# A two-layer graph kernel on one core: the runtime loop over the batches becomes eight written-out steps with constant waits

## The chip, the cores and the metric

The kernel runs on one core of a Trainium2 chip. The metric is the device time of one execution in microseconds (us), median of three runs. Engines in the text: PE (TensorE, matrix products and transposes), DVE (VectorE), ACT (ScalarE), POOL (GpSimd) and SP (SyncE, which here only issues the DMAs). Each engine runs its own instruction stream; they meet at semaphores.

## What is computed

For each of 8 batches there is a node table x (2048 nodes by 64 channels) and a dense 2048 by 2048 matrix adj. Two graph layers follow one another, all in float32:

```
h  = relu(layernorm(x))                                # layer 0
K  = 0.5 * (adj + adj^T) * sigmoid(U U^T)
d  = rsqrt(max(rowsum(K), 1e-12))
x  = x + w_scale * (d[:,None] * K * d[None,:]) @ h
h  = relu(layernorm(x)) @ W                            # layer 1
e  = f_src[:,None] + f_dst[None,:]                     # from leaky_relu(h) and a
dj = 0.8 * adj + 0.2 * e
A  = softmax(where(dj > 0, dj, -1e12), axis=1)
x  = x + relu(A @ h)
```

## The kernel before

Nodes are cut into 16 tiles of 128 rows. The gate sigmoid(U U^T) is made once and stays in SBUF. The program is a software pipeline over the batches, written by hand for each engine. A prologue makes layer 0 of batch 0, and then step b (b = 0 to 7) runs layer 1 of batch b and, between its instructions, layer 0 of batch b+1. A step has slots j = 1 to 15, one for each tile of layer 1 after tile 0 (tile 0's logits are made at the end of the step ahead).

In slot j the engines do, for layer 1 of batch b: DVE makes the logits of tile j (`logits`, L495, 128x2048, two SBUF inputs) and masks tile j-1 in four chunks of 512 (`masked`, L505); ACT makes the exponentials between them (L707) and the weighed rows (L718); PE multiplies them with the adjacency tile (`gather_row`, L924). For layer 0 of batch b+1 a table, ROWS_AT, puts one or two tile rows r into each of the slots 1 to 9: POOL adds the pairs adj and adj^T (`sum_unit`, L313), DVE multiplies by the gate and sums (`k_unit`, L456, two SBUF inputs) and finishes the degree (`degree`, L467 and L470), POOL takes its power -0.5 (`invert_degree`, L322), ACT scales the rows (L633) and copies transposed blocks (`left_row`, L623), PE transposes (L828) and multiplies (L849). Slots 10 to 15 hold the end of layer 0 and the next layer norm, and POOL's sums ahead for batch b+2 (SUMS_AHEAD_AT, slots 8 to 15 and the end of the step).

Semaphores count up over the whole run, so a wait in step b is on a number that grows with b. On every engine steps 0 to 5 are one runtime loop (`Fori(0, BATCH - 2)`), in which such a number is worked out in a register (rows named REGISTER_ALU or a bare ISA in the order of instructions, ahead of the waiting instruction). Steps 6 and 7, which have less to prefetch, follow the loop, written out, with constants. The place where the loop turns is called the seam here: on DVE it lies behind the masks and the variance (L484, L486) that end a step, and ahead of L495 for tile 1.

POOL's `move_x1` (L383) copies the finished layer-0 result to x1 in slot 2. Inside the loop it waits on POOL's own count of pair sums, in the written-out steps on its own count of outputs.

Of the kernel before, what the change touches and what calls it, by code (L numbers as in the profile page):

```python
# [23 lines left out]
BATCH, NODES, CH, RANK = 8, 2048, 64, 16  # L24
# [10 lines left out]
UNITS = [(r, c, min(c + UNIT, TILES)) for r in range(TILES) for c in range(r, TILES, UNIT)]  # L35
# [32 lines left out]
W_OUT = W_NAT + 2  # L68
W_STEP = W_OUT + 2
# [24 lines left out]

def work_base(b):

    return W_GATES if isinstance(b, int) and b == 0 else W_GATES + W_OUT + W_STEP * (b - 1)


def gnn_program(nc, x, pairs, adj_t, u_t, consts, out):  # L100
    with ExitStack() as ctx:  # L101
# [53 lines left out]
        s_sum = sem("pairs_summed")  # L155
# [62 lines left out]
        @block.sync  # L218
        def _(sp):
            def load_pair(b, n):  # L220
                sp.dma_start(pair[n % PAIR_SLOTS][:, 0:PAIR_AT[n + 1] - PAIR_AT[n]],
                             pairs[b, :, PAIR_AT[n]:PAIR_AT[n + 1]]).then_inc(s_pair[n % PAIR_SLOTS], 16)

            def load_pairs_behind(b, units, last):

                for n in units:
                    if n + PAIR_SLOTS < len(UNITS):
                        sp.wait_ge(s_sum, len(UNITS) * b + n + 1)
                        load_pair(b, n + PAIR_SLOTS)
                    elif not last:  # L230
                        sp.wait_ge(s_sum, len(UNITS) * b + n + 1)
                        load_pair(b + 1, n + PAIR_SLOTS - len(UNITS))

            def load_adjt(b, j):
                sp.dma_start(adjt[j % ADJT_SLOTS][:, :], adj_t[b, j, :, :]).then_inc(s_adjt[j % ADJT_SLOTS], 16)

            def load_adjt_behind(b, j, last):

                nxt = j + ADJT_SLOTS
                if nxt < TILES:  # L240
                    sp.wait_ge(s_mm1, TILES * b + j + 1)
                    load_adjt(b, nxt)
                elif not last:
                    sp.wait_ge(s_mm1, TILES * b + j + 1)
                    load_adjt(b + 1, nxt - TILES)

            def load_x(b):
                sp.dma_start(x_in[:, :], x[b, :, :]).then_inc(s_x, 16)

            def step(b, l0, more):  # L250
                for j in range(1, TILES):
                    if l0:
                        load_pairs_behind(b + 1, [n for r in ROWS_AT.get(j, []) for n in SUM_IN.get(r, [])], not more)
                    if j >= 2:
                        load_adjt_behind(b, j - 2, not l0)
                    if more:
                        load_pairs_behind(b + 2, SUMS_AHEAD_AT.get(j, []), False)
                    if j == J_CENTER and more:
                        sp.wait_ge(s_x1, b + 2)
                        load_x(b + 2)  # L260
                load_adjt_behind(b, TILES - 2, not l0)
                if more:
                    load_pairs_behind(b + 2, SUMS_AHEAD_END[:1], False)
                if l0:
                    load_adjt_behind(b, TILES - 1, False)
                if more:
                    load_pairs_behind(b + 2, SUMS_AHEAD_END[1:], False)
                sp.wait_ge(s_out, b + 1)
                sp.dma_start(out[b, :, :], left[:, AGG_T:AGG_T + ROW]).then_inc(s_stored, 16)

            load_pair(0, 0)
            sp.wait_ge(s_zero, 1)
            sp.dma_start(u_sb, u_t[:, :]).then_inc(s_u, 16)
            load_x(0)
            for n in range(1, PAIR_SLOTS):
                load_pair(0, n)
            sp.dma_start(cst[:, :], consts[:, :]).then_inc(s_cst, 16)
            load_pairs_behind(0, range(len(UNITS)), False)
            load_pairs_behind(1, UNITS_OF[0], False)
            for j in range(ADJT_SLOTS):  # L280
                load_adjt(0, j)
            sp.wait_ge(s_x1, 1)
            load_x(1)
            load_pairs_behind(1, range(len(UNITS_OF[0]), AHEAD), False)
            with sp.Fori(0, BATCH - 2) as b:
                step(b, True, True)
            step(BATCH - 2, True, False)
            step(BATCH - 1, False, False)
            sp.wait_ge(s_stored, 16 * (BATCH + 1))


# [1 line left out]
        def _(pool):  # L293
            def sum_unit(b, n):

                r, c0, c1 = UNITS[n]
                first = n == UNITS_OF[r][0]
                again = not (isinstance(b, int) and b == 0)
                if r >= UNIT:

                    if r == UNIT:
                        pool.wait_ge(s_filled, work_base(b) + TURN_AT[UNIT])
                    pool.wait_ge(s_mm0, TILES * b + r - UNIT + 1)
                elif r == 0 and first and again:

                    pool.wait_ge(s_filled, work_base(b - 1) + TURN_AT[TILES])
                    pool.wait_ge(s_mm0, TILES * b - 3)
                elif r == 5 and first and again:
                    pool.wait_ge(s_mm0, TILES * b)
                pool.wait_ge(s_pair[n % PAIR_SLOTS], 16 * (len(UNITS) // PAIR_SLOTS * b + n // PAIR_SLOTS + 1))  # L310
                at, w = K_AT[r] + (c0 - r) * P, (c1 - c0) * P
                p = pair[n % PAIR_SLOTS]
                nc.gpsimd.tensor_tensor(k_rows[:, at:at + w], p[:, 0:w], p[:, w:2 * w], ALU.add).then_inc(s_sum, 1)  # L313
# [62 lines left out]

            def move_x1(b):

                if isinstance(b, int):
                    pool.wait_ge(s_out, b)  # L380
                else:
                    pool.wait_ge(s_sum, len(UNITS) * (b + 1) + SUM_IN[4][-1] + 1)
                nc.gpsimd.tensor_tensor(x1[:, :], x1_next, one[:, 0:1].to_broadcast([P, ROW]),  # L383
                                        ALU.mult).then_inc(s_x1m, 1)

# [50 lines left out]
            sum_row(1, 4)  # L436
            normalize(2)
            sum_unit(1, AHEAD - 1)
            with pool.Fori(0, BATCH - 2) as b:
                step(b, True, True)  # L440
            step(BATCH - 2, True, False)
            step(BATCH - 1, False, False)


        @block.vector
        def _(dve):
            def k_unit(b, n):

                r, c0, c1 = UNITS[n]
                dve.wait_ge(s_sum, len(UNITS) * b + n + 1)  # L450
                if isinstance(b, int) and b == 0:
                    dve.wait_ge(s_drained, GATE_TURNS_BY[r])
                at, w = (c0 - r) * P, (c1 - c0) * P
                col = 6 * r + (1 if r >= UNIT or c0 > r else 0)
                k = k_rows[:, K_AT[r] + at:K_AT[r] + at + w]
                nc.vector.tensor_tensor_reduce(k, k,  # L456
                                               gate[:, GATE_AT[r] + at:GATE_AT[r] + at + w],
                                               0.5, 0.0, ALU.mult, ALU.add,
                                               deg_part[:, col:col + 1]).then_inc(s_k, 1)
# [139 lines left out]
            variance(2)  # L599
            masked(0, 0, (0, 1))  # L600
            make_k(1, [1])
            with dve.Fori(0, BATCH - 2) as b:
                step(b, True, True)
            step(BATCH - 2, True, False)
            step(BATCH - 1, False, False)


        @block.scalar
        def _(act):
            def left_row(b, r, turns):  # L610

                base = work_base(b) + TURN_AT[r]
                if r == 3 and not (isinstance(b, int) and b == 0):

                    act.wait_ge(s_stored, 16 * b)
                if r == 5 and not (isinstance(b, int) and b == 0):
                    act.wait_ge(s_x1m, b)
                for g in range(TURNS[r])[turns]:
                    w = (min(4 * g + 4, r) - 4 * g) * P
# [59 lines left out]

            def src_out(b, turns):  # L680

                if not (isinstance(b, int) and b == 0):
                    act.wait_ge(s_t, TILES * b)
                row = src_row[:, :].rearrange("p (q two n) -> p two q n", two=2, n=P)
                for k in turns:
# [4 lines left out]

            def dst_out(b):

                if not (isinstance(b, int) and b == 0):
                    act.wait_ge(s_p, CHUNKS * TILES * b)
                for m in range(2):
                    act.wait_ge(s_filled, work_base(b) + W_DST + m + 1)
# [108 lines left out]
            exponentials(0, 0, (0, 1))  # L805
            exponentials(0, 0, (2, 3))
            hidden_out(0)
            with act.Fori(0, BATCH - 2) as b:
                step(b, True, True)
            step(BATCH - 2, True, False)  # L810
            step(BATCH - 1, False, False)


        @block.tensor
        def _(pe):
# [15 lines left out]
            def multiply_row(b, r, chunks):  # L831

                pe.wait_ge(s_scaled, TILES * b + r + 1)
                if r == 0 and not (isinstance(b, int) and b == 0):
                    pe.wait_ge(s_agg, b)
                for q in chunks:
                    lo, hi = q * CHUNK, (q + 1) * CHUNK
# [142 lines left out]
            hidden_t(0)  # L980
            src_and_dst(0)
            hidden_nodes(0)
            with pe.Fori(0, BATCH - 2) as b:
                step(b, True, True)
            step(BATCH - 2, True, False)
            step(BATCH - 1, False, False)


# [28 lines left out]
```

## Time and profile before

| what | value |
|---|---|
| runs | 1290.06, 1292.84, 1289.6 us; median 1290.06 |
| profiled execution | span 1287.3 us from first to last instruction |
| what the profile records beside the span | no time of its own for the profiled execution; the median lies 2.8 us above the span |
| busy share | DVE 86%, PE 68%, POOL 64%, ACT 52% |
| instructions in the trace | 16602 |
| mean granted TensorE clock | 0.844 |

The busy share is the part of the span in which an engine has an instruction in work. An instruction that has started counts as busy to its end, also where it runs longer beside another engine's work. Register operations, branches and semaphore waits do not.

### The profile page before, as it was taken

How to read it: one execution, taken by the hardware profiler on the slowest of the kernel's cores; microseconds unless marked ns; L12 is line 12 of the kernel's file. 1: busy time of each engine (PE TensorE's matmuls, PEld its weight loads, DVE VectorE, ACT ScalarE, POOL GpSimd, SP SyncE). 2: the span in 40 equal slices, each digit the busy share in tenths (PEclk: the TensorE clock that was granted, in tenths of full speed). 3: DMA queues.
4: the chain of work that ended last, by engine and by line, in shares of the span. 5: the costliest groups of instructions: out<-in, count | busy, mean ns of one | idle time of the engine just before them, and what ended most of it. 6: DMA issues, size and time to landing. Idle time of an engine off the chain costs nothing. (4 is left out here: it accounts for less than half of the span.)

```text
span 1287.3 us, 16602 instructions
## 1 busy us (share of the span) xinstructions
PE 874.8 (68%) x3888; PEld 371.5 (29%) x3888; DVE 1106.8 (86%) x2386; ACT 672.4 (52%) x1546; POOL 825.8 (64%) x454
## 2 busy tenths in 40 slices
PE   7792579465885578655795658856687468957554
PEld 3341234132331224212341323313243123413111
DVE  4624898998989899898989989898998999897994
ACT  5351357552674447553485536654376444855553
POOL 5959865678657766667656786577675877632002
PEclk9896799687995889877997879959898779969667
DMA  6857467755586556665567555866557746443550
GB/s 221 287 169 304 154 227 278 287 211 222 172 340 222 212 204 244 262 249 205 208 262 284 202 229 199 314 224 245 205 207 268 280 171 246 163 163 131 202 189 34
DMA packets 48647, 286.31 MB, mean 222 GB/s; under 512 B 5408, under 2 KB 7584, under 8 KB 21920
## 3 DMA queue, kind: packets, MB, share of 16 engines
q1 hardware_dynamic: 48560, 285.50, 60.1%
q14 instruction: 75, 0.61, 0.1%
q8 instruction: 12, 0.20, 0.1%
HBM read 281.28 MB, written 4.19 MB: 222 GB/s over the span
## 5 line engine op out<-in xcount | busy, mean ns | idle before, releaser
L707 ACT ACTIVATE exps<-adjt,low 128x512 f32<-128x512 f32 x512 | 337.8, 688 | 174.9 <-DVE adjt L505 174.7
L313 POOL TENSOR_TENSOR k_rows<-pair 128x1024 f32<-128x1024 f32 (+1 forms) x192 | 370.9, 1941 | 27.7 <-PE work L828 19.9
L924 PE MATMUL acc<-adjt,weighed 128*64 128x512 f32 x1024 | 302.2, 724 | 119.4 <-ACT weighed L718 119.2
L505 DVE SCALAR_TENSOR_TENSOR adjt<-adjt,dst,exps 128x512 f32<-128x512 f32 x512 | 361.6, 743 | 19.8 <-ACT exps L707 15.5
L495 DVE CUSTOM_DVE_ANT_0 adjt<-adjt,src_row 128x2048 f32<-128x2048 f32 x128 | 335.8, 2623 | 38.1 <-issue 23.0
L322 POOL TENSOR_TENSOR deg_inv<-deg,minus_half 128x1 f32<-128x1 f32 x128 | 189.7, 1483 | 169.1 <-DVE deg L470 169.0
L456 DVE CUSTOM_DVE_ANT_0 k_rows<-k_rows,gate 128x1024 f32<-128x1024 f32 (+1 forms) x192 | 260.5, 1380 | 29.6 <-POOL k_rows L313 24.8
L849 PE MATMUL acc<-k_rows,scaled 128*64 128x512 f32 (+3 forms) x640 | 184.2, 585 | 50.8 <-ACT scaled L633 50.8
L849 PE MATMUL acc<-left,scaled 128*64 128x512 f32 (+3 forms) x576 | 159.0, 540 | 39.6 <-ACT scaled L633 39.5
L623 ACT ACTIVATE left<-work 128x512 f32<-128x512 f32 (+3 forms) x288 | 147.6, 517 | 45.5 <-PE work L828 34.7
L828 PE MATMUL work<-cst,k_rows 128*128 128x128 f32 x960 | 147.4, 288 | 24.8 <-ACT left L623 11.1
L924 PEld LDWEIGHTS acc<-adjt,weighed 128*64 128x64 f32 x1024 | 74.2, 158 | 277.3 <-ACT weighed L718 167.7
L828 PEld LDWEIGHTS work<-cst,k_rows 128*128 128x128 f32 x960 | 104.7, 143 | 156.2 <-issue 87.7
L633 ACT ACTIVATE scaled<-x_norm,deg_inv 128x64 f32<-128x64 f32 x128 | 44.4, 347 | 178.5 <-POOL deg_inv L322 175.8
L360 POOL TENSOR_TENSOR hidden<-hidden,flag 128x1024 f32<-128x1024 f32 x8 | 18.5, 2308 | 140.6 <-ACT weighed L718 140.6
L849 PEld LDWEIGHTS acc<-k_rows,scaled 128*64 128x64 f32 x640 | 62.6, 145 | 90.4 <-ACT scaled L633 53.5
L351 POOL TENSOR_TENSOR ln_var<-ln_var,minus_half 128x16 f32<-128x16 f32 x16 | 48.6, 3039 | 43.9 <-DVE ln_var L486 43.1
L718 ACT ACTIVATE weighed<-hidden,total_inv 128x64 f32<-128x64 f32 x128 | 43.7, 342 | 61.9 <-DVE total_inv L518 61.9
L849 PEld LDWEIGHTS acc<-left,scaled 128*64 128x64 f32 x576 | 40.2, 136 | 105.8 <-ACT scaled L633 65.4
L883 PE MATMUL work<-cst,x_norm 128*128 128x128 f32 x64 | 15.7, 427 | 62.7 <-POOL x_norm L353 62.7
L899 PE MATMUL work<-left,cst 128*128 128x512 f32 x64 | 38.1, 750 | 27.8 <-DVE left L524 27.8
L623 ACT ACTIVATION_READ_ACCUMULATOR left<-work 128x1 f32 x288 | 56.9, 198 | 0.0
(63 smaller groups left out, 815.9 us busy)
## 6 DMA issues: line engine op xcount, KB each, us to landing
adjt<-adj_t SPq DMA_DIRECT2D x128, 1024.0 KB, 5.1
pair<-adj_pairs SPq DMA_DIRECT2D x80, 1024.0 KB, 5.2
pair<-adj_pairs SPq DMA_DIRECT2D x16, 896.0 KB, 5.0
pair<-adj_pairs SPq DMA_DIRECT2D x16, 768.0 KB, 6.1
pair<-adj_pairs SPq DMA_DIRECT2D x16, 640.0 KB, 4.0
pair<-adj_pairs SPq DMA_DIRECT2D x16, 512.0 KB, 3.7
pair<-adj_pairs SPq DMA_DIRECT2D x16, 384.0 KB, 3.3
x_in<-x_rows SPq DMA_DIRECT2D x8, 512.0 KB, 6.5
```

The costliest lines, as they stand in the source:

```text
L313: nc.gpsimd.tensor_tensor(k_rows[:, at:at + w], p[:, 0:w], p[:, w:2 * w], ALU.add).then_inc(s_sum, 1)
L322: nc.gpsimd.tensor_tensor(deg_inv[:, r:r + 1], deg[:, r:r + 1], minus_half[:, r:r + 1], ALU.pow).then_inc(s_deg, 1)
L351: nc.gpsimd.tensor_tensor(ln_var[:, :], ln_var[:, :], minus_half[:, :], ALU.pow).then_inc(s_rstd, 1)
L456: nc.vector.tensor_tensor_reduce(k, k, gate[:, GATE_AT[r] + at:GATE_AT[r] + at + w], 0.5, 0.0, ALU.mult, ALU.add, deg_part[:, col:col + 1] ...
L495: nc.vector.tensor_tensor_reduce(a, a, src_row[:, :], -0.8, 3.0e38, ALU.add, ALU.min, low[:, j:j + 1]).then_inc(s_t, 1)
L505: nc.vector.scalar_tensor_tensor(a, a, dst[:, j:j + 1], exps[:, (q % 2) * CHUNK:(q % 2 + 1) * CHUNK], ALU.is_lt, ALU.mult, part_sum[:, 4 * ...
L623: nc.scalar.activation(left[:, at:at + w], bank(k)[:, 0:w], ACT.Identity, accum_out=deg_part[:, 6 * r + 2 + g:6 * r + 3 + g]).then_inc(s_d ...
L633: nc.scalar.activation(scaled[r % 2][:, :], x_norm[:, r * CH:(r + 1) * CH], ACT.Relu, scale=deg_inv[:, r:r + 1]).then_inc(s_scaled, 1)
L707: nc.scalar.activation(exps[:, (q % 2) * CHUNK:(q % 2 + 1) * CHUNK], adjt[j % ADJT_SLOTS][:, q * CHUNK:(q + 1) * CHUNK], ACT.Exp, bias=low ...
L828: t = pe.transpose(bank(k)[:, (c % 4) * P:(c % 4 + 1) * P], k_rows[:, at:at + P], ident)
L849: m = pe.matmul(acc[:, a - lo:z - lo], lw, rhs, start=(r == 0), stop=(r == TILES - 1 and n == len(parts) - 1))
L924: m = pe.matmul(chunk_of(acc1, q), weighed[j % 2][:, :], adjt[j % ADJT_SLOTS][:, q * CHUNK:(q + 1) * CHUNK], start=(j == 0), stop=False)
```

## The change

The three lines that stood for the steps on each of the five engines, a runtime loop of six and two calls behind it, become one Python loop over all eight steps, which is unrolled when the program is built. With b a Python number everywhere, each wait is on a constant, and the tests `isinstance(b, int)` go. Nothing is reordered and no transfer is added. `move_x1` takes the form that only the written-out steps had.

```
-    return W_GATES if isinstance(b, int) and b == 0 else W_GATES + W_OUT + W_STEP * (b - 1)
+    return W_GATES if b == 0 else W_GATES + W_OUT + W_STEP * (b - 1)
...
             def move_x1(b):
 
-                if isinstance(b, int):
+                if b > 0:
                     pool.wait_ge(s_out, b)
-                else:
-                    pool.wait_ge(s_sum, len(UNITS) * (b + 1) + SUM_IN[4][-1] + 1)
                 nc.gpsimd.tensor_tensor(x1[:, :], x1_next, one[:, 0:1].to_broadcast([P, ROW]),
                                         ALU.mult).then_inc(s_x1m, 1)
...
-            with dve.Fori(0, BATCH - 2) as b:
-                step(b, True, True)
-            step(BATCH - 2, True, False)
-            step(BATCH - 1, False, False)
+            for b in range(BATCH):
+                step(b, b + 1 < BATCH, b + 2 < BATCH)
```

The last piece stands in the same form for SP, POOL, ACT and PE.

First place: DVE around the seam. In the kernel before, the end of the loop's body, from the last gate products of the step to the turn of the loop; the branch leads back to the row of L495 for tile 1 at the loop's head, which reads like the last row here, the one of step 6.

```order
L450 REGISTER_ALU
L456 ISA k_rows,deg_part<-k_rows,gate 128x1024 [waits pairs_summed]
L456 ISA deg_part 128x1
L450 REGISTER_ALU
L456 ISA k_rows,deg_part<-k_rows,gate 128x896 [waits pairs_summed]
L456 ISA deg_part 128x1
L484 TENSOR_REDUCE ln_var<-left 128x16 [waits ln_squared]
L486 TENSOR_SCALAR ln_var<-ln_var 128x16 [waits ln_squares_summed]
L602 REGISTER_ALU
L602 COMPARE_AND_BRANCH
L495 ISA adjt1,low<-adjt1,src_row 128x2048 [waits adjt_loaded1]
```

The same place after the change, between steps 0 and 1; the seams up to step 6 read alike (DVE's lines are numbered six lower).

```order
L450 ISA k_rows,deg_part<-k_rows,gate 128x1024 [waits pairs_summed]
L450 ISA deg_part 128x1
L450 ISA k_rows,deg_part<-k_rows,gate 128x896 [waits pairs_summed]
L450 ISA deg_part 128x1
L478 TENSOR_REDUCE ln_var<-left 128x16 [waits ln_squared]
L480 TENSOR_SCALAR ln_var<-ln_var 128x16 [waits ln_squares_summed]
L489 ISA adjt1,low<-adjt1,src_row 128x2048 [waits adjt_loaded1]
```

The register row and the branch are gone, and tile 1's logits stand right behind the variance.

Second place: DVE in slot 4, from the end of slot 3 to the logits of tile 4 (`adjt0`). The two rows of `deg` are `degree` for row 5, on which POOL's `invert_degree` waits. In the kernel before:

```order
L513 TENSOR_SCALAR summed,total_sum<-part_sum 128x4 [waits masked_chunks_made]
L518 RECIPROCAL total_inv<-total_sum 128x1 [waits totals_summed]
L464 REGISTER_ALU
L467 TENSOR_REDUCE deg<-deg_part 128x1 [waits k_units_made,work_drained]
L469 REGISTER_ALU
L470 TENSOR_SCALAR deg<-deg 128x1 [waits degrees_summed]
L490 ISA
L495 ISA adjt0,low<-adjt0,src_row 128x2048 [waits adjt_loaded0]
```

After the change:

```order
L507 TENSOR_SCALAR summed,total_sum<-part_sum 128x4 [waits masked_chunks_made]
L512 RECIPROCAL total_inv<-total_sum 128x1 [waits totals_summed]
L461 TENSOR_REDUCE deg<-deg_part 128x1 [waits k_units_made,work_drained]
L464 TENSOR_SCALAR deg<-deg 128x1 [waits degrees_summed]
L489 ISA adjt0,low<-adjt0,src_row 128x2048 [waits adjt_loaded0]
```

Three register rows are gone; of these the bare ISA stood between the degree and the logits. Slots 8 and 12 and the next step's tile 0 use the same buffer and had the same row.

## Rows read from the trace of the kernel before

**Rows 1.** Page: busy us (share of the span) and instructions of each engine.
```profile
PE 874.8 (68%) x3888; PEld 371.5 (29%) x3888; DVE 1106.8 (86%) x2386; ACT 672.4 (52%) x1546; POOL 825.8 (64%) x454
```

**Rows 2.** DVE's waits from 275 to 1033.3: us in total, times, longest.
```profile
DVE adjt L495 <- issue: 22.7, 5, 4.7
```

**Rows 3.** DVE's wait of that kind from 1033.4 to the end.
```profile
DVE adjt L495 <- issue: 0.3, 1, 0.3
```

**Rows 4.** Timeline at a loop turn: start, us, engine; ACT, POOL, DVE.
```profile
600.76 0.28 ACT L623 ACTIVATE left<-work 128x128 f32<-128x128 f32 x1 [2.23 <-issue]
594.37 2.92 POOL L351 TENSOR_TENSOR ln_var<-ln_var,minus_half 128x16 f32<-128x16 f32 x1
598.89 2.52 DVE L495 CUSTOM_DVE_ANT_0 adjt<-adjt,src_row 128x2048 f32<-128x2048 f32 x1 [4.60 <-issue]
```

**Rows 5.** The same place between steps 5 and 6: POOL, DVE.
```profile
1048.38 4.89 POOL L351 TENSOR_TENSOR ln_var<-ln_var,minus_half 128x16 f32<-128x16 f32 x1
1048.21 2.28 DVE L495 CUSTOM_DVE_ANT_0 adjt<-adjt,src_row 128x2048 f32<-128x2048 f32 x1
```

Busy us and instructions of each engine (PE, PEld, DVE, ACT, POOL), granted clock, DMA share and GB/s follow the window and its length in each row of the next groups.

**Rows 6.** Windows, logits tile 0 to tile 9: steps 0, 1, 5, 6.
```profile
135.43:219.46 84.03, 61.41 (x330) 28.71 (x332) 79.36 (x184) 49.28 (x133) 54.72 (x34) 0.92 0.58 206
275.58:370.06 94.48, 72.12 (x374) 32.90 (x376) 85.32 (x195) 51.79 (x139) 63.74 (x39) 0.91 0.60 221
...
881.27:975.75 94.48, 70.93 (x371) 31.97 (x372) 85.08 (x195) 51.69 (x139) 63.69 (x39) 0.93 0.60 222
1033.38:1124.12 90.74, 72.05 (x376) 32.80 (x377) 83.67 (x196) 51.20 (x139) 66.16 (x38) 0.91 0.55 197
```

**Rows 7.** Windows of step 3: tiles 0 to 2, 3, 4, 8.
```profile
579.41:611.24 31.83, 18.97 (x82) 8.45 (x82) 26.99 (x44) 11.25 (x24) 24.27 (x12) 0.73 0.55 207
...
623.16:632.01 8.85, 7.50 (x41) 3.09 (x41) 8.63 (x26) 5.24 (x16) 3.20 (x3) 1.00 0.67 253
632.01:640.83 8.82, 7.10 (x41) 3.50 (x42) 8.61 (x19) 5.78 (x15) 7.09 (x4) 1.00 0.32 84
...
664.55:673.89 9.34, 9.34 (x57) 4.81 (x56) 6.26 (x19) 7.86 (x24) 2.05 (x3) 1.00 0.67 261
```

**Rows 8.** Windows of step 6, the same pieces.
```profile
1033.38:1059.77 26.39, 14.54 (x72) 7.20 (x71) 26.14 (x45) 8.85 (x19) 21.30 (x11) 0.76 0.48 188
...
1071.67:1081.80 10.13, 9.86 (x54) 4.21 (x52) 10.01 (x25) 6.96 (x20) 4.71 (x3) 1.00 0.93 357
1081.80:1091.06 9.26, 7.31 (x42) 3.43 (x42) 8.28 (x20) 5.63 (x16) 7.54 (x4) 1.00 0.33 87
...
1114.53:1124.12 9.59, 9.59 (x60) 4.85 (x58) 6.22 (x20) 7.89 (x24) 3.19 (x2) 1.00 0.34 114
```

**Rows 9.** Timeline, POOL and DVE in slots 2 and 3: step 3, then step 6.
```profile
619.05 1.89 POOL L383 TENSOR_TENSOR x<-left,one 128x1024 f32<-128x1024 f32 x1
...
1071.42 1.89 POOL L383 TENSOR_TENSOR x<-left,one 128x1024 f32<-128x1024 f32 x1
1071.67 3.78 DVE L495 CUSTOM_DVE_ANT_0 adjt<-adjt,src_row 128x2048 f32<-128x2048 f32 x1
```

**Rows 10.** Timeline, start of slot 4: step 3, then step 6.
```profile
631.97 0.55 POOL L322 TENSOR_TENSOR deg_inv<-deg,minus_half 128x1 f32<-128x1 f32 x1 [5.60 <-DVE deg L470]
...
1081.80 2.29 DVE L495 CUSTOM_DVE_ANT_0 adjt<-adjt,src_row 128x2048 f32<-128x2048 f32 x1
1081.86 2.64 POOL L322 TENSOR_TENSOR deg_inv<-deg,minus_half 128x1 f32<-128x1 f32 x1 [5.48 <-DVE deg L470]
```

**Rows 11.** Windows, logits tile 15 to the next tile 0: steps 0, 5.
```profile
263.80:275.60 11.80, 7.83 (x22) 2.72 (x18) 11.50 (x21) 6.20 (x13) 8.22 (x4) 0.93 0.74 284
...
1020.10:1033.40 13.30, 8.42 (x22) 3.25 (x18) 11.53 (x20) 6.35 (x13) 8.50 (x4) 0.87 0.59 243
```

**Rows 12.** DMA queues of step 3: packets, MB, share of 16 engines.
```profile
q14 instruction: 11, 0.09, 0.2%
```

**Rows 13.** DMA queues of step 6.
```profile
q14 instruction: 5, 0.04, 0.1%
```

More of the change, by code:

```diff
@@ L284, in _ @@
             load_pairs_behind(1, range(len(UNITS_OF[0]), AHEAD), False)
-            with sp.Fori(0, BATCH - 2) as b:
-                step(b, True, True)
-            step(BATCH - 2, True, False)
-            step(BATCH - 1, False, False)
+            for b in range(BATCH):
+                step(b, b + 1 < BATCH, b + 2 < BATCH)
             sp.wait_ge(s_stored, 16 * (BATCH + 1))
@@ L297, in sum_unit @@
                 first = n == UNITS_OF[r][0]
-                again = not (isinstance(b, int) and b == 0)
+                again = b > 0
                 if r >= UNIT:
@@ L438, in _ @@
             sum_unit(1, AHEAD - 1)
[L439 to L442, printed above, removed]
+            for b in range(BATCH):
+                step(b, b + 1 < BATCH, b + 2 < BATCH)
         @block.vector
@@ L450, in k_unit @@
                 dve.wait_ge(s_sum, len(UNITS) * b + n + 1)
-                if isinstance(b, int) and b == 0:
+                if b == 0:
                     dve.wait_ge(s_drained, GATE_TURNS_BY[r])
@@ L601, in _ @@
             make_k(1, [1])
-            with dve.Fori(0, BATCH - 2) as b:
-                step(b, True, True)
-            step(BATCH - 2, True, False)
-            step(BATCH - 1, False, False)
+            for b in range(BATCH):
+                step(b, b + 1 < BATCH, b + 2 < BATCH)
         @block.scalar
@@ L612, in left_row @@
                 base = work_base(b) + TURN_AT[r]
-                if r == 3 and not (isinstance(b, int) and b == 0):
+                if r == 3 and b > 0:
                     act.wait_ge(s_stored, 16 * b)
-                if r == 5 and not (isinstance(b, int) and b == 0):
+                if r == 5 and b > 0:
                     act.wait_ge(s_x1m, b)
@@ L680, in src_out @@
             def src_out(b, turns):
-                if not (isinstance(b, int) and b == 0):
+                if b > 0:
                     act.wait_ge(s_t, TILES * b)
@@ L691, in dst_out @@
             def dst_out(b):
-                if not (isinstance(b, int) and b == 0):
+                if b > 0:
                     act.wait_ge(s_p, CHUNKS * TILES * b)
@@ L807, in _ @@
             hidden_out(0)
[L808 to L811, printed above, removed]
+            for b in range(BATCH):
+                step(b, b + 1 < BATCH, b + 2 < BATCH)
         @block.tensor
@@ L833, in multiply_row @@
                 pe.wait_ge(s_scaled, TILES * b + r + 1)
-                if r == 0 and not (isinstance(b, int) and b == 0):
+                if r == 0 and b > 0:
                     pe.wait_ge(s_agg, b)
@@ L982, in _ @@
             hidden_nodes(0)
[L983 to L986, printed above, removed]
+            for b in range(BATCH):
+                step(b, b + 1 < BATCH, b + 2 < BATCH)
 def kernel(x, adj, L0_gnn_U, L0_gnn_w_scale, L1_gnn_W, L1_gnn_a):
```

## The prediction

> **What bounds the kernel now.** I read the page's busy shares first. DVE is in work for 1106.8 us, more than any other engine, with POOL at 825.8 and PE at 874.8 [rows 1]. A busy share says little about where the idle time lies, so the next view was DVE's waits over the five turns of the loop. There one entry is the change's target: before the logits of tile 1, DVE waited for "issue", that is for nothing that the profile shows, 5 times, 22.7 us in all, 4.54 each [rows 2]. From the fall-through out of the loop to the end, one wait of that kind is left, 0.3 us [rows 3]. The timeline puts the wait at the turn: L495 starts at 598.89 after 4.60 us of idleness [rows 4], while between steps 5 and 6, where the same branch isn't taken, L495 runs at once at 1048.21 [rows 5]. The last view was a set of windows that cut each step at the starts of logits. The piece from tile 0 to tile 9, in which the seam lies, I call the head. It takes 94.48 us in steps 1 to 5, five times alike (first and last shown), and 90.74 in step 6 [rows 6].
>
> That last number carries the prediction. Step 6 has constants on every engine, is entered without a jump, and has in its head the same work on all engines but one sum ahead of POOL's in slot 8. So the kernel before already holds one specimen of what steps 1 to 5 become.
>
> **What the loop turn costs, and why not all of it comes back.** Each engine turns at its own time. DVE idles 4.60 us, ACT 2.23 [rows 4]. ACT's idleness ends at 600.76, when DVE itself had been back for under two microseconds and has the gate products of two rows to do before it needs ACT's block, so ACT's is covered. POOL shows no idleness at its turn, and PE none that ends DVE's waits.
>
> The Trainium skill, Runtime: NRT & Kernel Launch, section on instruction fetch mechanics, says that a taken branch to a target outside the small instruction window waits for a fetch of the target page, which is the kind of pause that [rows 4] show on DVE and ACT. The Trainium skill, Advanced Engine Details and Errata, section on control flow timing, speaks against the change: it puts a compare-and-branch at about 108 ns, by which five turns would be an estimated 0.5 us, and the time would stay at 1289.5. The trace has 4.60 us at a turn, so I go by the row.
>
> While DVE idles, POOL is not idle. At a turn in the loop its power for the layer norm (L351) takes 2.92 us [rows 4], in step 6 it takes 4.89 [rows 5], because DVE's L495 starts beside it and one waits for the other. So a part of DVE's pause was time in which POOL worked alone. By pieces, step 3 against step 6 [rows 7, 8]:
>
> - Tiles 0 to 2, with the turn: 31.83 to 26.39, 5.44 us saved. That is 0.84 more than the idleness, since POOL's additions meet other work of DVE behind the seam.
> - Tile 3: 8.85 to 10.13, 1.28 lost. In step 3 `move_x1` ran at 619.05 and was over before the logits of tile 3; in step 6 it starts at 1071.42, and the logits at 1071.67 stand for 3.78 us beside it [rows 9].
> - Tile 4: 8.82 to 9.26, 0.44 lost. This is the register row that goes. In the loop the bare ISA between the degree and the logits lets POOL's power of degree 5 start first, at 631.97, and take 0.55. In step 6 the logits start at 1081.80 and the power at 1081.86, and it takes 2.64, so that ACT, PE and the rows behind it are late [rows 10].
> - Tile 8: 9.34 to 9.59, 0.25 lost, by the same row in slot 8. PE is busy all through this piece.
> - The rest, tile 2 and tiles 5 to 7, by subtraction: 35.64 to 35.37, 0.27 saved in four slots where register rows go.
>
> The sum is 3.74 a head. The steps' heads differ from step 6's in nothing else that the order shows, so I take it five times: **18.7 us saved**.
>
> **The parts that step 6 doesn't show.** Step 0's head (84.03 [rows 6]) has no turn ahead of it, so only its register rows go: 0.44 and 0.25 lost, 0.27 saved, **0.4 us lost**.
>
> The tails of steps 0 to 5, from tile 9 on, have POOL's sums ahead, which step 6 lacks. Their register rows are worth between nothing, if POOL or PE sets the pace, and 0.07 us a slot as in the four slots above, 2.8 us for seven slots six times. I take **0.5 us saved**, near the lower end, because DVE there often waits for POOL's sums and for PE.
>
> The end of a step, tile 15 to the next tile 0, takes 11.80 us at a granted clock of 0.93 and up to 13.30 at 0.87 (six ends, first and last shown, 76.1 us together) [rows 11]. There PE makes the src products for which ACT and then DVE's next logits wait, and whether it has the upper level of the clock (2.4 GHz) or the lower (1.2) depends on how its idleness falls. The change shifts every step, so each end may change sides: all six short would save 5.3 us, all long would cost 3.7. I take no change, and keep both for the range.
>
> `move_x1` now waits on POOL's own finished output of the step before instead of on its own last sum; both are done when it is reached, so the price is that of the row it stands in, already in step 6.
>
> The written-out stream has to be fetched as it runs. The loop's DVE and ACT bodies are fetched anew on each turn already (11 pieces in step 3 [rows 12]), and step 6 with its 5 [rows 13] shows no pause. The cover is the work that an engine has before it reaches the new block; if it is gone, the price is a pause like that of the turn.
>
> Sum: 18.7 - 0.4 + 0.5 = 18.8 us. The profiled span is 1287.3, so 1268.5 after; the median of the runs lies 2.8 above the span, and with the same distance the time is **1271.3 us**.
>
> **The rivals.** (a) The likeliest, as above: 1271.3, own range 1266 to 1275 by the ends of the steps.
>
> (b) The whole pause comes back, 22.7 us, because POOL catches up elsewhere: 1290.06 - 22.7 = 1267.4, and with short ends down to 1262. For it speaks that tile 0 to 2 saves even more than the pause; against it, that step 6 gives 1.7 back within six slots.
>
> (c) Half is given back in the tails. POOL enters the sums ahead later relative to DVE, and DVE's logits run longer beside them, as beside `move_x1` in [rows 9]. About 1.9 us a step lost again: 1290.06 - 9.4 = 1280.7. For it: the tails with sums ahead have no specimen with constants. Against it: POOL's first sum ahead waits for PE's last transposes of row 15 in slot 8, which come with the head, so a delay of POOL from the seam should end there.
>
> (d) Nothing is gained: another wait takes the place of DVE's pause, such as the exponentials or PE's rows. Then 1290. Against it is the 90.74 of step 6.
>
> (e) Slower: the written-out stream pauses at fetches inside the steps. More than one piece a step is DVE's, and in the tails of steps 0 to 5 the DMA engines are busier than in step 6 (shares of 0.59 to 0.74 in [rows 11]). One exposed pause of 4.54 us in each of steps 0 to 6 would cost 31.8 against 18.8 gained: 1303. It decides from 2.7 us a step. Against it: neither the prologue nor steps 6 and 7 show DVE such a pause.
>
> **How the numbers follow.** Chances: (a) 0.62, (b) 0.14, (c) 0.14, (d) 0.05, (e) 0.05. The predicted time is that of (a). The range 1265 to 1279 holds nearly all of (a), two thirds of (b) and some of (c), 0.8 in all. A measurement tells about 0.3% (3.9 us) from no change: faster holds (a), (b) and (c), 0.90; the same 0.05, slower 0.05.
>
> **What would show it.** DVE's waits lack the "issue" entry of 4.5 us; a larger entry inside a step is (e). The heads of steps 1 to 5 take about 90.7 and that of step 0 84.4. In slot 3 the logits take 3.78 us beside `move_x1`, and POOL's power of degrees 5 and 13 takes 2.64 instead of 0.55. The tails from tile 9 to 15 stay as long as before within 0.5 us; if they grow by 2, it is (c). The prediction is wrong if the heads shrink by less than 3 us, or if the ends of steps all fall to one side.

## The result and the profile after

The changed kernel takes 1275.1 us (median of 4 runs, 1273.1 to 1276.18), the kernel before 1291.01 in the same number of runs: ratio 0.9876, 95% interval 0.9862 to 0.989. It is 1.2% faster. The forecast was 1271.3, 3.8 us too low, with 1265 to 1279 as its range.

The page first: span, busy shares, and DMA queues with their packets. The span fell from 1287.3 to 1271.3 us.

```profile
span 1271.3 us, 13677 instructions
...
PE 882.1 (69%) x3888; PEld 375.7 (30%) x3888; DVE 1092.1 (86%) x2386; ACT 666.1 (52%) x1546; POOL 843.4 (66%) x454
...
q8 instruction: 31, 0.51, 0.2%
q14 instruction: 44, 0.36, 0.1%
```

2925 instructions are gone from the stream, none of them among the work that counts as busy (the counts are those of [rows 1]). POOL's busy time grew by 17.6 us with the same 454 instructions: its powers, which stand longer beside DVE's work, grew by more than that (the degrees', L320, by 11.8, the layer norm's, L349, by 9.9). The written-out stream is fetched in 75 pieces (the two queues' packets); before, the page had 87.

DVE's waits in steps 1 to 5 (us in total, times, longest), against [rows 2]:

```profile
DVE adjt L499 <- ACT exps L699: 24.6, 47, 1.6
DVE deg L461 <- ACT left L615: 14.1, 14, 2.4
DVE adjt L489 <- issue: 4.0, 8, 1.0
```

The 22.7 us of "issue" ahead of the logits are gone. The 4.0 left are eight waits of 1.0 us at most. The longest, at the end of step 1, is ahead of tile 0's logits at 426.78, which start 0.17 us after ACT's last src row is done; so ACT ended it, not the stream, and rival (e) did not come. Waits for ACT's exponentials took the place of the pause in part.

Next the windows from the logits of tile 0 to those of tile 9: step 0, step 1, the longest and the last of steps 1 to 5, the sum of these five, and step 6.

```profile
136.63:220.63 84.00, 62.82 (x330) 29.13 (x332) 77.76 (x184) 49.29 (x133) 57.22 (x33) 0.90 0.56 204
277.93:368.49 90.56, 72.03 (x374) 32.72 (x376) 83.58 (x196) 51.04 (x139) 67.18 (x39) 0.91 0.63 232
...
722.32:813.50 91.18, 72.87 (x381) 33.25 (x382) 83.30 (x195) 52.06 (x140) 68.30 (x39) 0.91 0.64 235
870.69:961.27 90.58, 71.72 (x370) 32.56 (x372) 83.23 (x196) 51.04 (x139) 67.18 (x39) 0.91 0.63 232
sum 453.73, PE 362.50 PEld 163.79 DVE 416.75 ACT 256.30 POOL 334.33; mean PE 72.50 PEld 32.76 DVE 83.35 ACT 51.26 POOL 66.87
...
1018.49:1109.06 90.57, 72.09 (x374) 32.82 (x376) 83.59 (x195) 51.04 (x139) 66.02 (x38) 0.91 0.55 197
```

Steps 1 to 5 have become copies of step 6, as forecast from [rows 6]: 453.73 us instead of 5 times 94.48, so 18.7 us saved. Inside them slot 3 and slot 4, here of step 2, read as in [rows 8], with the logits of tile 3 beside `move_x1` again:

```profile
464.95:475.07 10.12, 9.85 (x54) 4.21 (x53) 10.01 (x25) 6.96 (x20) 4.72 (x3) 1.00 0.87 351
475.07:484.32 9.25, 7.31 (x41) 3.42 (x41) 8.28 (x20) 5.63 (x16) 7.54 (x4) 1.00 0.35 94
```
```profile
464.70 1.89 POOL L379 TENSOR_TENSOR x<-left,one 128x1024 f32<-128x1024 f32 x1
464.95 3.79 DVE L489 CUSTOM_DVE_ANT_0 adjt<-adjt,src_row 128x2048 f32<-128x2048 f32 x1
```

The loss is at the ends of the steps, tile 15 to the next tile 0 (the column after POOL is the granted clock):

```profile
264.71:277.93 13.22, 8.71 (x22) 3.26 (x18) 11.54 (x21) 6.29 (x13) 8.60 (x4) 0.86 0.59 242
412.60:426.78 14.18, 9.63 (x23) 4.26 (x22) 11.52 (x20) 6.46 (x13) 8.70 (x4) 0.76 0.60 225
561.35:574.25 12.90, 8.88 (x22) 3.24 (x18) 11.52 (x21) 6.31 (x13) 8.68 (x4) 0.85 0.64 249
...
sum 80.58, PE 53.42 PEld 21.38 DVE 69.13 ACT 38.08 POOL 51.78; mean PE 8.90 PEld 3.56 DVE 11.52 ACT 6.35 POOL 8.63
```

All six are long, 80.6 us together against 76.1, and two are longer than any end of before. PE's timeline in the longest of them:

```profile
412.76 1.98 PE L881 MATMUL work<-left,cst 128*128 128x512 f32 x4
419.29 6.68 PE L889 MATMUL work<-left,cst 128*128 128x512 f32 x8 [4.55 <-DVE left L518]
```

PE idles 4.55 us for DVE's leaky step (L518, the leaky relu ahead of the src products), the granted clock falls to its lower level in that time, and the src products run 6.68 us. Their own windows, in the longest end of before that [rows 11] show and then here:

```profile
1026.88:1032.21 5.33, 5.33 (x8) 1.95 (x8) 3.90 (x9) 2.38 (x5) 2.85 (x2) 0.71 0.19 78
```
```profile
419.29:425.97 6.68, 6.68 (x11) 2.77 (x11) 4.83 (x12) 2.96 (x5) 2.94 (x2) 0.55 0.28 118
```

In the two short ends of before the same products took 3.79 us at 1.00.

The account of the 16.0 us of span: heads of steps 1 to 5, 18.7 saved; head of step 0, 0.2 saved (84.16 to 84.00; the logits of before stand at 135.38 and 219.54, a little outside the window in [rows 6]); tails of steps 0 to 5 (tile 9 to 15), 1.8 saved, as the sums of their windows show, before and after:

```profile
sum 265.39, PE 141.55 PEld 52.61 DVE 259.13 ACT 138.63 POOL 200.38; mean PE 23.59 PEld 8.77 DVE 43.19 ACT 23.10 POOL 33.40
```
```profile
sum 263.56, PE 140.44 PEld 52.32 DVE 255.75 ACT 134.80 POOL 198.15; mean PE 23.41 PEld 8.72 DVE 42.63 ACT 22.47 POOL 33.03
```

Six ends, 4.5 lost; the prologue, 1.2 lost (the logits of step 0 start at 136.63 instead of 135.38); steps 6 and 7, whose code is the same, 1.1 saved. The last two are no effect of the change that a run shows: over all kernels here the prologue takes 135.3 to 137.5 us, and steps 6 and 7 together 252.8, here, to 255.6.

### The profile page after: what moved, and what is told of

It reads as the page before. It is cut to its first block and busy times, and to the rows that moved or that the text cites. A ratio compares the mean times of both kernels' runs of the same rounds, so it can differ in the third digit from the quotient of the medians.

```text
span 1271.3 us, 13677 instructions
## 1 busy us (share of the span) xinstructions
PE 882.1 (69%) x3888; PEld 375.7 (30%) x3888; DVE 1092.1 (86%) x2386; ACT 666.1 (52%) x1546; POOL 843.4 (66%) x454
## 5 line engine op out<-in xcount | busy, mean ns | idle before, releaser
L699 ACT ACTIVATE exps<-adjt,low 128x512 f32<-128x512 f32 x512 | 332.6, 685 | 170.6 <-DVE adjt L499 170.4
L489 DVE CUSTOM_DVE_ANT_0 adjt<-adjt,src_row 128x2048 f32<-128x2048 f32 x128 | 341.4, 2667 | 16.9 <-ACT src_row L679 7.6
L320 POOL TENSOR_TENSOR deg_inv<-deg,minus_half 128x1 f32<-128x1 f32 x128 | 201.5, 1576 | 132.8 <-DVE deg L464 132.6
L450 DVE CUSTOM_DVE_ANT_0 k_rows<-k_rows,gate 128x1024 f32<-128x1024 f32 (+1 forms) x192 | 246.4, 1307 | 29.3 <-POOL k_rows L311 24.7
L839 PE MATMUL acc<-k_rows,scaled 128*64 128x512 f32 (+3 forms) x640 | 189.9, 603 | 56.6 <-ACT scaled L625 56.6
L349 POOL TENSOR_TENSOR ln_var<-ln_var,minus_half 128x16 f32<-128x16 f32 x16 | 58.5, 3655 | 44.8 <-DVE ln_var L480 44.0
L889 PE MATMUL work<-left,cst 128*128 128x512 f32 x64 | 45.2, 871 | 30.4 <-DVE left L518 30.4
```

The costliest lines, as they stand in the source:

```text
L320: nc.gpsimd.tensor_tensor(deg_inv[:, r:r + 1], deg[:, r:r + 1], minus_half[:, r:r + 1], ALU.pow).then_inc(s_deg, 1)
L349: nc.gpsimd.tensor_tensor(ln_var[:, :], ln_var[:, :], minus_half[:, :], ALU.pow).then_inc(s_rstd, 1)
L450: nc.vector.tensor_tensor_reduce(k, k, gate[:, GATE_AT[r] + at:GATE_AT[r] + at + w], 0.5, 0.0, ALU.mult, ALU.add, deg_part[:, col:col + 1] ...
L489: nc.vector.tensor_tensor_reduce(a, a, src_row[:, :], -0.8, 3.0e38, ALU.add, ALU.min, low[:, j:j + 1]).then_inc(s_t, 1)
L699: nc.scalar.activation(exps[:, (q % 2) * CHUNK:(q % 2 + 1) * CHUNK], adjt[j % ADJT_SLOTS][:, q * CHUNK:(q + 1) * CHUNK], ACT.Exp, bias=low ...
L839: m = pe.matmul(acc[:, a - lo:z - lo], lw, rhs, start=(r == 0), stop=(r == TILES - 1 and n == len(parts) - 1))
```

## The experiments

The theory was that DVE's pause at the loop's turn is what the change removes, that the other engines' turns are covered, and that what is given back lies in named places: slot 3, slots 4 and 8, and the clock at the ends. The rivals stand with each run. Each kernel was timed beside the kernel before, which took 1289.36 to 1290.21 there and 1291.01 beside the changed kernel. A difference of two medians from different groups is uncertain by about as much, and the spans of the profiled executions are given with it.

**The steps written out on DVE alone.** In the kernel before:

```
-            with dve.Fori(0, BATCH - 2) as b:
-                step(b, True, True)
-            step(BATCH - 2, True, False)
-            step(BATCH - 1, False, False)
+            for b in range(BATCH):
+                step(b, b + 1 < BATCH, b + 2 < BATCH)
```

> The steps are written out on DVE alone; SP, POOL, ACT and PE keep the loop and its registers. Theory 1 (DVE's pause at the turn is what the change removes; the other engines' turns are covered): the five heads fall to about 90.6 us and the time to 1270 to 1279 us by the ends of the steps. Theory 2 (the turns and register rows of the other engines, ACT's pause of 2.2 us above all, hold a part): only some of it comes, 1280 to 1288.

1274.9 us, ratio 0.9895 (0.9866 to 0.9925): all of the gain, as far as the intervals tell. The heads of steps 1 and 5, and ACT's wait at its turns:

```profile
279.29:369.91 90.62, 71.91 (x375) 32.79 (x376) 83.78 (x196) 51.23 (x139) 67.06 (x39) 0.91 0.62 232
...
869.42:960.03 90.61, 72.14 (x374) 32.77 (x376) 83.42 (x195) 51.03 (x139) 67.05 (x39) 0.91 0.62 231
```
```profile
ACT left L621 <- issue: 11.7, 5, 2.5
```

The four other engines may keep their loops, with ACT's five pauses and every register row, and the heads fall all the same. Theory 2 falls for the heads.

**The loop on DVE alone**, the reverse edit on the four others.

> The reverse: the loop on DVE alone, the steps written out on the four others. Theory 1: DVE's pause of 4.5 us stands at five turns, heads of about 94.5 us, 1288 to 1295 us. Theory 2: a part of the gain is kept, 1280 to 1287.

1285.33 us, ratio 0.9974 (0.9959 to 0.9989): outside what theory 1 gave, inside what theory 2 gave. The windows of two heads and two ends (steps 1, 5, 0, 5):

```profile
276.14:370.59 94.45, 70.51 (x375) 32.14 (x377) 84.95 (x196) 51.49 (x139) 63.88 (x39) 0.93 0.59 223
877.05:971.48 94.43, 70.64 (x374) 32.16 (x376) 85.06 (x196) 51.50 (x139) 63.87 (x39) 0.93 0.61 222
264.46:276.14 11.68, 8.00 (x22) 2.83 (x18) 11.45 (x20) 6.18 (x13) 8.60 (x4) 0.92 0.71 274
1015.58:1027.26 11.68, 7.91 (x22) 2.83 (x18) 11.45 (x20) 6.19 (x13) 8.80 (x4) 0.92 0.71 273
```

The heads are those of the loop, to 0.06 us, so nothing of the gain is kept in them, where theory 2 puts it. All six ends came out short, 70.1 us together against 76.1, and that is more than the 5.3 us by which the span (1282.0) lies under the one before. The time alone would have spoken for theory 2: the range that I gave for theory 1, 1288 to 1295, had no room for six short ends.

**Two steps in a turn**, on all engines:

```
-            with dve.Fori(0, BATCH - 2) as b:
-                step(b, True, True)
+            with dve.Fori(0, (BATCH - 2) // 2) as i:
+                step(i * 2, True, True)
+                step(i * 2 + 1, True, True)
```

> The loop on all five engines, with two steps in a turn, so that three turns of five go and the register waits stay. Theory 1 (a fixed pause for each taken branch): three heads at about 90.6 us, two at 94.5, 11.2 us saved: 1280 us, within 4 by the ends of the steps. Theory 3 (a longer body makes the pause longer, or the registers cost the rest): the remaining pauses are over 5 us, or the heads without a turn stay over 92 us, 1284 or more.

1277.74 us, ratio 0.9916 (0.9887 to 0.9945). The heads of steps 1, 2 and 4, of which 2 and 4 hold a turn:

```profile
278.18:368.82 90.64, 71.93 (x374) 32.87 (x376) 84.36 (x195) 51.25 (x139) 64.74 (x39) 0.91 0.62 232
424.88:519.39 94.51, 72.16 (x375) 32.89 (x376) 85.41 (x195) 51.81 (x139) 63.78 (x39) 0.91 0.60 223
721.76:816.24 94.48, 72.00 (x375) 32.88 (x377) 85.39 (x196) 51.84 (x139) 63.76 (x39) 0.91 0.60 223
```

A head is 3.9 us shorter exactly where no turn precedes it, though all waits are on registers; DVE's "issue" fell to 9.1 us in all, 4.4 us at most, so a body twice as long did not make DVE's pause longer. The five heads together gave 11.5 us, 11.2 were forecast; the ends, 74.9 us, gave 1.2 more. This run also parts the turn from the register rows. In a head without a turn, slot 3 takes 10.07 us, as after the change, but slots 4 and 8 take 8.83 and 9.33, as in the loop, with POOL's power at 0.55. All register rows of a head together are worth under 0.1 us: 90.65 with them, 90.57 without.

The other engines turned differently here. In the kernel before, POOL (104 instructions in the body, register rows counted), SP (168) and PE (581) go on within 0.25 us of their branch. With two steps in the body POOL still does (205 instructions), but SP (334) goes on after 3.4 to 3.5 us, and PE's branch (1144) stands for 4.0 and 4.3 us, with queued weight loads running beside it. In all, bodies of 104 to 205 instructions turned without a pause (POOL, SP), bodies of 334 to 953 paused (SP, ACT, DVE), and PE paused at 1144 and not at 581.

**PE kept busy ahead of the src products.** In the changed kernel:

```
                     if l0 and j == TILES - 1:
+                        for _ in range(3):
+                            pe.matmul(acc0[:, 0:CHUNK], ident, gate[:, 0:CHUNK], start=True, stop=True)
                         src_and_dst(b + 1)
```

> The changed kernel with three more products of PE (128x512, into the accumulator of layer 0 that has been copied out, results unused) in its idle time ahead of the src products at the end of the step. Theory 4 (the ends of the steps grew because TensorE's clock falls to the lower level during that idle time): the clock stays at the upper level, the six ends take about 11.8 us instead of 12.9 to 14.2, 8 to 10 us saved: 1265 to 1267. Rival (the ends grew by DVE, ACT or POOL): the ends stay, 1274 to 1278.

1266.08 us, ratio 0.9832 (0.9803 to 0.9861). The same end as above, with the sum of the six ends and PE's src products:

```profile
410.56:422.25 11.69, 9.20 (x26) 3.76 (x24) 11.43 (x21) 6.30 (x13) 8.77 (x4) 1.00 0.69 273
...
sum 70.09, PE 55.43 PEld 22.52 DVE 68.54 ACT 37.76 POOL 52.31; mean PE 9.24 PEld 3.75 DVE 11.42 ACT 6.29 POOL 8.72
```
```profile
412.55 2.74 PE L933 MATMUL acc<-gate,cst 128*128 128x512 f32 x6
417.26 3.85 PE L889 MATMUL work<-left,cst 128*128 128x512 f32 x8 [1.97 <-DVE left L518]
```

The granted clock is at its upper level (1.00) throughout, the src products take 3.85 us, all six ends 11.7. Three products a step whose results nobody uses, 2.74 us, give back 10.5 us of ends. The span fell by less, 6.5 us (1271.3 to 1264.8): steps 6 and 7 took 2.6 longer, and heads and tails of steps 0 to 5 1.0 each.

**The same products in the loop kernel before.**

> The kernel before, with its loop, and the three further products of PE at the end of the step. Theory 4: heads of 94.5 us as before, six ends at 11.7 us instead of 76.1 us together, 5 to 6 us saved: 1283 to 1285; against the changed kernel with the same products (1266.1) the written-out steps are then worth 17 to 19 us. Rival (the products help only behind the change): 1289 to 1291.

1284.85 us, ratio 0.9963 (0.9946 to 0.998), ends 70.6 us, heads 94.5. With the ends out of play on both sides, the written-out steps are worth 1284.85 - 1266.08 = 18.8 us. The two were not timed side by side; each lies beside its own runs of the kernel before, at 1289.36 and 1289.47. Their spans differ by 18.0 (1282.8 and 1264.8): 17.9 in the heads of steps 0 to 5, nothing saved in the tails (264.2 and 264.6).

**POOL's power ahead of the logits.** In the changed kernel, on DVE:

```
                     if rows and ended[0] >= 0:
                         degree(b + 1, ended[0])
+                        dve.wait_ge(s_degc, TILES * (b + 1) + ended[0] + 1)
```

> The changed kernel with one more wait on DVE: after the degree that stands right ahead of a tile's logits (slots 2 to 9), DVE waits until that degree is written, so that POOL's power can start before the logits. Theory 5 (without the register rows the logits start first and the power stands behind them for 2.6 us, which costs 0.44 us in slot 4 and 0.25 in slot 8): the powers take 0.55 us, slot 4 falls from 9.24 to about 8.85 us and slot 8 from 9.59 to 9.35, other slots grow by 0.1 for the wait: 1270 to 1275. Rival (the two slots are longer for another reason): slots 4 and 8 stay, every slot from 2 to 9 grows by 0.1 or more: 1278 to 1282.

1262.54 us, ratio 0.9792 (0.9759 to 0.9824), faster than both forecasts. POOL and DVE at the start of slot 4 in step 2, of the changed kernel and then of this one:

```profile
475.14 2.63 POOL L320 TENSOR_TENSOR deg_inv<-deg,minus_half 128x1 f32<-128x1 f32 x1 [5.48 <-DVE deg L464]
```
```profile
470.39 0.55 POOL L320 TENSOR_TENSOR deg_inv<-deg,minus_half 128x1 f32<-128x1 f32 x1 [5.48 <-DVE deg L464]
...
470.53 2.29 DVE L489 CUSTOM_DVE_ANT_0 adjt<-adjt,src_row 128x2048 f32<-128x2048 f32 x1 [0.21 <-DVE deg L464]
```

DVE waits 0.21 us, and the power takes 0.55 instead of 2.63. The first power of each slot from 4 to 8 changes so, and POOL's 128 powers of degrees take 123.2 us in all instead of 201.5. Slot 4 fell from 9.25 to 8.93. But slot 8 fell by only 0.12, and slots 5 and 7, in which the power had stood behind the logits in the loop kernel too, gave 0.3 and 0.5 more: 1.1 us a head. My expectation had counted slots 4 and 8 alone. In the profiled execution the seven heads give 7.9 us and the tails of steps 0 to 5 1.5; 3.0 more are ends, which summed to 77.6, and 1.7 is lost in the rest, so the span fell by 10.7 (1271.3 to 1260.6).

**`move_x1` one row later**, on POOL in the changed kernel:

```
                         for r in ROWS_AT.get(j, []):
                             row(b + 1, r, SUM_IN.get(r, []))
-                    if j == 2:
+                            if r == 5:
+                                move_x1(b)
+                    elif j == 2:
                         move_x1(b)
```

> The changed kernel with move_x1 put behind the power of degree 3 in slot 3 instead of at the end of slot 2 (step 7 unchanged). Theory 6 (what the heads give back in slot 3 is the logits of tile 3 standing behind move_x1): these logits take 2.29 us instead of 3.78, slot 3 falls from 10.12 to about 8.9 us, 8 to 9 us saved over seven steps: 1266, within 4 by the ends. Rival (the delay only moves on, to ACT's blocks of row 5 that wait for move_x1, or to DVE's gate products): slots 3 and 4 together stay at 19.4 us: 1275.

1267.76 us, ratio 0.9832 (0.98 to 0.9865): within the 4 us that theory 6 gave, but not for its reason alone. Slot 3 of step 2, and what POOL and DVE do in it:

```profile
462.37:471.85 9.48, 9.37 (x52) 4.20 (x51) 9.21 (x25) 6.96 (x20) 5.98 (x3) 1.00 0.93 356
```
```profile
465.04 1.89 POOL L379 TENSOR_TENSOR x<-left,one 128x1024 f32<-128x1024 f32 x1
...
462.37 2.29 DVE L491 CUSTOM_DVE_ANT_0 adjt<-adjt,src_row 128x2048 f32<-128x2048 f32 x1
...
466.18 1.83 DVE L452 CUSTOM_DVE_ANT_0 k_rows<-k_rows,gate 128x1024 f32<-128x1024 f32 x1
```

The logits no longer wait (2.29 us), as forecast, but `move_x1` now meets the gate product behind them (1.83 us instead of 1.22) and slot 3 keeps half of the loss: 0.64 us saved a step, and slots 3 and 4 together 18.71 where the rival had 19.4. The seven heads give 5.0 us and not 8 to 9; that the time came out near 1266 is owed to the ends (77.5, 3.1 saved).

**Combinations.** The three products with `move_x1` later:

> The three further products of PE at the end of the step and move_x1 in slot 3, both, on the changed kernel. Theories 4 and 6 add: six ends at 11.7 us, slot 3 at 8.9 us: 1257 to 1259. If slot 3 only moves its delay: 1266.

1260.27 us, ratio 0.9776 (0.9743 to 0.9808): slot 3 gives 0.64 us a step and not 1.2, so the time lies between. The three products with DVE's wait:

> The changed kernel with the three further products of PE at the end of the step and DVE's wait behind the degree. If both act for their own reasons they add: heads of 89.5 us, six ends of 11.7: about 1256 us. If the run with DVE's wait was fast by lucky ends alone: 1264 to 1266.

1256.02 us, ratio 0.9745 (0.971 to 0.978): they add. All three:

> The same with move_x1 in slot 3 as well. If slot 3 falls by the 0.6 us that it fell alone, seven times: 1251 to 1253. If DVE's wait already gives POOL that time, or the delays trade places: 1255 to 1257.

1250.7 us, ratio 0.9702 (0.9663 to 0.974), where all three add: 39 us under the kernel before, and some 24 under the changed one. A head and slot 3 of it:

```profile
275.02:363.55 88.53, 71.89 (x377) 33.00 (x378) 81.37 (x196) 51.50 (x139) 63.28 (x39) 0.90 0.64 238
457.14:466.31 9.17, 9.17 (x53) 4.14 (x50) 8.69 (x25) 6.82 (x20) 5.66 (x4) 1.00 0.97 356
```

## Why the prediction was right, and where it was not

- **DVE's pause at the turn.** Right. The head of step 6 as the specimen gave 3.74 us a head, 18.7 in all; measured 18.7. Both halves of the theory hold: DVE written out alone shortens all five heads, and with two turns left, two heads keep their 94.5 us. The Trainium skill's account of a taken branch (Runtime: NRT & Kernel Launch, instruction fetch mechanics) fits these runs: the pause comes and goes with the taken branch, on DVE and ACT; PE, to which that page gives the larger buffer, turned without one in the kernel before (581 instructions), but not with two steps in the body (1144). That the pause is a fetch is the page's account; the traces show the pause and its place. The 0.5 us that the prediction estimated from a compare-and-branch alone did not come: DVE's branch itself takes 0.07 us in the trace, the idleness behind it 4.5.
- **What comes back.** Right in slots 3 and 4, to 0.01 us. The run with two steps in a turn shows the reasons apart: slot 3's loss comes with the missing turn, those of slots 4 and 8 with the missing register rows. An order of two instructions, 0.04 us one way or 0.07 the other, decides whether POOL's power takes 0.55 or 2.63 us. Taking the reasons away gives back 0.64 of the 1.28 us in slot 3 (`move_x1` later) and 0.3 of the 0.4 in slot 4 (DVE's wait). The Trainium skill (SBUF — State Buffer, who interferes with whom) says that a VectorE instruction with two SBUF inputs contends with a GpSimd instruction that reads SBUF, for a shared port pair that is an exclusive lock, and that the order of issue decides which of the two is blocked. Both cases agree with it: `move_x1` had 1.64 us left when the logits started, which took 1.50 longer (3.79 instead of 2.29), and the logits had 2.22 left when the power started, which took 2.08 longer.
- **Head of step 0.** Forecast 0.4 lost, measured 0.2 saved. The losses in slots 4 and 8 came as forecast (0.43 and 0.25), but slots 1 to 3 gave 0.57, where step 6 could not show it apart from the turn.
- **Tails.** Forecast 0.5 saved, measured 1.8, inside the bounds of 0 to 2.8. Rival (c) did not come: the tails did not grow. That the register rows gave the 1.8 isn't shown. 0.9 is the tail of step 4 alone (43.19), whose head is 0.6 longer (91.18) because the logits of tile 9 came late. With DVE alone written out the six tails took 265.7 us (265.4 before); with the four others written out, 264.6; and with the products of PE the loop's took 264.2, the written-out 264.6.
- **The ends of the steps.** This term failed. I took no change, between 5.3 saved and 3.7 lost; they lost 4.5, outside the bounds, since I took the longest end of before as the longest possible. All six came out long, which the prediction itself had named as a sign of being wrong. In before the src products had at worst a granted clock of 0.68 (5.39 us); here it is 0.55 in two of the ends. The mechanism that I named for the two lengths holds, as three products show that keep the clock up.
- **The sum.** 18.8 forecast, 16.0 measured in the span. The forecast, which has the ends at nothing, is 18.8, and the two kernels with the clock kept up also differ by 18.8; but to the tenth that is luck, as their spans differ by 18.0 and the tails gave nothing there. The time stayed within the range because the range had been kept wide for the ends, 7.7 us above the sum.

What stays open is why the ends of this program fall long and those with the loop on DVE alone short. In the short ends of before the clock rises to its upper level ahead of the src products and stays there (in step 0 at 265.42, for products from 270.60). In the long ones it falls around the start of the products or in them (here in step 1 at 418.50, for products from 419.29). What moves that fall no run here varies by itself.

## What to carry to other kernels

A runtime loop on the engine that sets the pace can cost a pause at each turn, 4.5 us here; look for idleness that waits for nothing, and write out the loop on that engine alone. If one pass already runs without the turn, it is the best forecast of the others. After any change of step length, look at the granted clock where the pace-setting engine waits for PE, and compare kernels with that effect held still before crediting the edit.

## What was not expected of the hardware

Three unused products of 128x512 at the end of a step (2.74 us of PE) made six ends 10.5 us shorter, and the run 9.0 us by the medians, 6.5 by the spans. And an extra wait on the busiest engine (0.21 us, in eight slots of a step) made the kernel faster by 12.6 us by the medians and 10.7 by the spans, of which the heads and tails show 9.4, because it let a small instruction of POOL start ahead of a long one of DVE.
